# Half of the softmax sums of six attention steps move from ScalarE to VectorE

## The chip, the cores and the metric

The kernel runs on 1 core of one Trainium2 chip. The metric is the device time of one execution in microseconds (us); lower is better. Times of single engines and instructions come from one profiled execution.

## What is computed

A Flamingo-style layer over 16 sequences of 128 tokens with 512 channels: cross attention to a context of 128 tokens (16 query heads in 4 groups, RMS norm, rotary embedding, a causal mask), then a feed-forward net of 2048 hidden channels with an exact GELU. Both are added to `x` through a tanh gate.

```python
def reference(x, ctx_512, g_xattn, g_ffn, ...):
    x = x + tanh(g_xattn[0]) * xattn(layernorm(x), ctx_512, ctx_512, ...)
    x = x + tanh(g_ffn[0]) * ffn(layernorm(x), W0, bias0, W1, bias1)

# in xattn:
    scores = jnp.einsum('bgnqd,bgkd->bgnqk', qg, k) * scale
    scores = jnp.where(causal, scores, -1e30)
    attn = jax.nn.softmax(scores, axis=-1)
    out = jnp.einsum('bgnqk,bgkd->bgnqd', attn, v)
    return out @ w_out.T
# in ffn:
    D = jnp.dot(X.astype(jnp.float32), W0.T) + bias0
    D = jax.nn.gelu(D, approximate=False).astype(jnp.float16)
    E = jnp.dot(D.astype(jnp.float32), W1.T) + bias1
```

The softmax of a head is a 128x128 tile: the exponentials of one row are divided by their sum.

## The kernel before

Each engine has its own program, written out by hand, and semaphores tie them together. The work goes in steps: step `s` (0 to 15) is the attention of sequence `s`, with the end of sequence `s - 1` in it (values applied, output projection, residual). From step 5 (`EARLY`) on, each step is cut into 8 places, `place = PLACES * s + p`, and at each place TensorE also does one unit of the feed-forward net. This net works on groups of 4 sequences (512 tokens): 16 units of its first layer (`first_product`, L824, 8 matmuls of 128x512 each, into one of two PSUM banks) and then 16 of the second (`second_product`, L841). So first-layer units stand beside the attention of steps 5, 6, 9, 10, 13 and 14, second-layer units beside steps 7, 8, 11, 12 and 15. After step 16 the last group's 32 units run alone.

In a step beside the first layer, from step 6 on, TensorE's order is: transposes of queries and keys (L721, L723), transposes of the previous sequence's probabilities (L744), unit of place 0, scores (L762), values (L777), unit of place 1, projection (L787), unit of place 2, units 3 to 7. A unit writes the bank that the unit two before it used, so it waits for `hidden_rounded`: ScalarE must have read that unit's result (`activate`, L436, a GELU of 128x512 with a bias column). Unit 3 waits for the GELU of unit 1.

ScalarE's order in such a step: copies, GELU of place 0, a table load for Exp (L440: the load and a one-element ACTIVATE), 16 exponentials (L410), a table load for Gelu, the GELUs of places 1 to 7. Step 5 differs: there the 16 exponentials come first, and the GELUs of places 0 and 1 follow them; unit 2 waits for that of place 0. An exponential reads and writes one head's 128x128 fp32 tile in `probs`, takes its bias from the column `minus_max`, and with `accum_out` also gives the row sums to a column of `prob_sum`; the trace shows this as two instructions, ACTIVATE and ACTIVATION_READ_ACCUMULATOR. It waits for `masked`, which VectorE counts up head by head (`mask_and_max`, L531).

VectorE's order around it (from step 6): widen place 0's hidden tile to fp32r (`widen`, L600), normalise the next sequence, mask groups 0 and 1, copy `mixed`, mask groups 2 and 3, reciprocal of the first 8 sums (`invert(s, 0)`, L541), `moments` of sequence s + 2 (L496 to L509), `add_residual` (L559, waits for the projection), reciprocal of the last 8 sums (`invert(s, 1)`), `x2_statistics` (L564 to L568), widen of places 1 and 2, `normalise_x2` (L575, waits for GpSimd's inverse root), widen of places 3 to 7. Three fp16 hidden tiles form a ring (`H16_RING`), so the GELU of a place waits until the tile of three places before is widened: that of place 4 for the widen of place 1.

GpSimd multiplies the exponentials by the reciprocals (`scale_probs`, L339, one call for each group of 4 heads; groups 0 and 1 after `invert(s, 0)`, 2 and 3 after `invert(s, 1)`). The result is first needed by the transposes at the start of the next step. In steps 5 and 6 GpSimd and VectorE also split the second layer's weights (L344, L585).

Of the kernel before, what the change touches and what calls it, by code (L numbers as in the profile page):

```python
# [7 lines left out]
P = 128  # L8
SEQS = 16
D = 512  # L10
HEADS = 16
GROUPS = 4
PER_GROUP = HEADS // GROUPS
# [20 lines left out]
PLACES = 8  # L34
# [13 lines left out]
ALU = mybir.AluOpType  # L48
ACT = mybir.ActivationFunctionType
# [7 lines left out]
def first_unit(place):  # L57

    n = place - FIRST_PLACE
    return (n // UNITS, n % UNITS) if 0 <= n < FFN_GROUPS * UNITS and n % UNITS < FC else None  # L60
# [11 lines left out]
def x_transposes(s):  # L72

    slots = {0: (3, 2), 1: (2, 4), 2: (1, 6), 3: (1, 4)}
    return [(j, slots[j % TILES][1]) for j in range(TILES, SEQS) if j + slots[j % TILES][0] == s]

def x_transposed_before(s):
    return TILES + sum(len(x_transposes(r)) for r in range(s))

def after(eng, semaphore, value):
    if value > 0:
        eng.wait_ge(semaphore, value)

def build(nc, x, ctx, g_xattn, g_ffn, q_norm_w, k_norm_w, w_out_t, w0_t, bias0_in, w1_t, bias1_in, cos_in, sin_in, out):
    stack = ExitStack()
    with stack:
        def sem(name):  # L90
            return stack.enter_context(nc.semaphore(name))

        def sb(name, shape, dt=FP32):
            return stack.enter_context(nc.sbuf_tensor(name, shape, dt))
# [28 lines left out]
        probs = sb("probs", [P, HEADS * P])  # L123
# [14 lines left out]
        minus_max = sb("minus_max", [P, HEADS])  # L138
        prob_sum = sb("prob_sum", [P, HEADS])
# [48 lines left out]
        scored = sem("scored")  # L188
        masked = sem("masked")
        exped = sem("exped")  # L190
        inverted = sem("inverted")
        scaled = sem("scaled")
        probs_transposed = sem("probs_transposed")
# [27 lines left out]
        def probs_of(s):  # L221
            return probs_odd if s < EARLY and s % 2 else probs
# [166 lines left out]
        def _(act):  # L389
# [16 lines left out]
            def exponentials(s, groups):  # L406
                for h in range(groups[0] * PER_GROUP, (groups[-1] + 1) * PER_GROUP):
                    act.wait_ge(masked, HEADS * s + h + 1)
                    row = probs_of(s)[:, h * P:(h + 1) * P]
                    nc.scalar.activation(row, row, ACT.Exp, bias=minus_max[:, h:h + 1], scale=-1.0,  # L410
                                         accum_out=prob_sum[:, h:h + 1]).then_inc(exped, 1)

            def cast_w0(f):
                act.wait_ge(w0_raw_landed[f], 16)
# [39 lines left out]
            for s in range(EARLY):  # L454
                if s:
                    copy_probs(s - 1, 2)
                exponentials(s, (0, 1, 2))
                copy_queries(s + 1)
                exponentials(s, (3,))
                copy_probs(s, 0)  # L460
                copy_probs(s, 1)
                for f in W0_CASTS.get(s, ()):
                    cast_w0(f)
                if s >= 2:
                    copy_x(s - 2)
            copy_probs(EARLY - 1, 2)
            copy_x(TILES - 1)
            for s in range(EARLY, SEQS + 1):
                place = PLACES * s
                if s > EARLY:  # L470
                    if s < SEQS:
                        copy_queries(s)
                    copy_probs(s - 1, 0)
                    copy_probs(s - 1, 2)
                    activate(place)
                    if s < SEQS and first_unit(place):
                        load_table(ACT.Exp, 2 * s)
                if s < SEQS:
                    exponentials(s, (0, 1, 2, 3))
                if first_unit(place + 1):  # L480
                    load_table(ACT.Gelu, 2 * s + 1)
                if s == EARLY:
                    activate(place)
                for p in range(1, PLACES):
                    activate(place + p)
                    for j, behind in x_transposes(s):
                        if p == behind:
                            copy_x(j)
# [4 lines left out]
        def _(dve):  # L493
# [29 lines left out]
            def mask_and_max(s, groups):  # L523
                for g in groups:
# [4 lines left out]
                    for n in range(PER_GROUP):  # L529
# [3 lines left out]
                            in1=causal[:, :], scale=-1.0, scalar=3.0e38, op0=ALU.add, op1=ALU.min,  # L533
                            accum_out=minus_max[:, h:h + 1]).then_inc(masked, 1)

            def invert(s, half):
                heads = slice(half * HEADS // 2, (half + 1) * HEADS // 2)
                dve.wait_ge(exped, HEADS * s + (half + 1) * HEADS // 2)

                after(dve, scaled, GROUPS * s)  # L540
                nc.vector.reciprocal(inv_sum[:, heads], prob_sum[:, heads]).then_inc(inverted, 1)  # L541
# [80 lines left out]
            n = QK // HD  # L622
# [19 lines left out]
            for s in range(EARLY):  # L642
                normalise(s + 1)
                if s:
                    copy_probs(s - 1, 3)
                mask_and_max(s, (0, 1))
                if s:
                    copy_mixed(s - 1)
                mask_and_max(s, (2, 3))
                invert(s, 0)  # L650
                moments(s + 2)
                if s >= 2:
                    normalise_x2(s - 2)
                if s:
                    add_residual(s - 1)
                invert(s, 1)
                if s:
                    x2_statistics(s - 1)
                for f in W0_SUBS.get(s, ()):
                    split_w0(f)  # L660
            normalise_x2(TILES - 1)
            for s in range(EARLY, SEQS + 1):
# [13 lines left out]
                if s < SEQS:  # L676
                    mask_and_max(s, (2, 3))
                    invert(s, 0)
# [27 lines left out]
        def _(pe):  # L706
            def transpose_qk(s):
                pe.wait_ge(roped, s + 1)
                if s <= EARLY:

                    to_q, to_k = ps_scores[0], ps_scores[1]
                    after(pe, masked, HEADS * s - 2 * PER_GROUP)
                else:

                    to_q, to_k = ps_mixed, ps_proj
                    pe.wait_ge(mixed_copied, s - 1)
                    pe.wait_ge(residual_added, s - 1)
                    pe.wait_ge(x_copied, x_transposed_before(s))
                for n in range(PER_GROUP):
                    cols = slice(n * P, (n + 1) * P)  # L720
                    last = nc.tensor.transpose(to_q[:, cols], qk_cos[:, cols], ident[:, :])  # L721
                last.then_inc(q_transposed, 1)
                nc.tensor.transpose(to_k[:, 0:P], qk_cos[:, D:QK], ident[:, :]).then_inc(k_transposed, 1)  # L723
# [42 lines left out]
            def apply_values(s):  # L766

                if s < EARLY:
                    after(pe, x_copied, s - 1 if s < EARLY - 1 else TILES)
                    keep_busy(ps_mixed, 2)  # L770
                if s == SEQS - 1:
                    pe.wait_ge(x_copied, x_transposed_before(SEQS))
                for g in range(GROUPS):
                    pe.wait_ge(probs_copied[g], s + 1)
                for g in range(GROUPS):
                    rows = slice(g * HD, (g + 1) * HD)
                    last = nc.tensor.matmul(ps_mixed[rows, :], ctx_ring[:, s % X_RING, rows], probs_t[:, g, :],  # L777
                                            start=True, stop=True)
                last.then_inc(values_applied, 1)
# [145 lines left out]
```

## Time and profile before

| | us |
|---|---|
| median of 3 runs | 445.58 (445.27 to 445.69) |
| profiled execution, its own time | 443.96 |
| span of the profile | 442.0 |

| engine | busy us | share | instructions |
|---|---|---|---|
| PE (TensorE matmul) | 405.0 | 92% | 2284 |
| DVE (VectorE) | 247.1 | 56% | 945 |
| ACT (ScalarE) | 217.2 | 49% | 708 |
| POOL (GpSimd) | 177.0 | 40% | 185 |

Busy shares are means over the whole span. Two instructions of one engine may overlap: the listed duration of one runs until its result is written, and the next may start before that, so start-to-start distance, not duration, tells what one costs its engine. The ends of matmuls are modelled.

### The profile page before, as it was taken

How to read it: one execution, taken by the hardware profiler on the slowest of the kernel's cores; microseconds unless marked ns; L12 is line 12 of the kernel's file. 1: busy time of each engine (PE TensorE's matmuls, PEld its weight loads, DVE VectorE, ACT ScalarE, POOL GpSimd, SP SyncE).
4: the chain of work that ended last, by engine and by line, in shares of the span. 5: the costliest groups of instructions: out<-in, count | busy, mean ns of one | idle time of the engine just before them, and what ended most of it. 6: DMA issues, size and time to landing. Idle time of an engine off the chain costs nothing.

```text
span 442.0 us, 7131 instructions
## 1 busy us (share of the span) xinstructions
PE 405.0 (92%) x2284; PEld 291.4 (66%) x2284; DVE 247.1 (56%) x945; ACT 217.2 (49%) x708; POOL 177.0 (40%) x185
## 2 busy tenths in 40 slices
PE   6489888899993989999999999999999999999996
PEld 2356545758572567776758686857677777888884
DVE  5787889756936747566483837484645333222111
ACT  2676867664842515276675625194857311233000
POOL 4667878654742924426081707162430400000000
PEclk9599999999998899999999999999999999999998
DMA  6995234451205011134737021036543000484001
GB/s 197 334 344 211 73 140 173 155 211 52 91 1 176 16 55 54 50 106 145 236 106 229 2 78 32 24 120 198 185 158 128 25 24 24 153 281 163 24 24 47
DMA packets 28212, 53.51 MB, mean 121 GB/s; under 512 B 3088, under 2 KB 13456, under 8 KB 28048
## 3 DMA queue, kind: packets, MB, share of 16 engines
q1 hardware_dynamic: 27456, 52.97, 36.1%
q8 instruction: 18, 0.29, 0.3%
q10 hardware_dynamic: 720, 0.10, 0.1%
q14 instruction: 18, 0.15, 0.1%
HBM read 40.48 MB, written 12.58 MB: 120 GB/s over the span
## 4 chain that ended last, share of the span: by engine, by line
PE 65%; ACT 14%; DVE 9%; POOL 4%; issue 4%; DMA 2%; SPq 0%; DVEq 0%; POOLq 0%
PE bank L841 27%; PE bank L824 22%; ACT probs L410 8%; PE bank L787 7%; PE bank L744 4%; ACT L440 3%; DVE w_split L580 2%; ACT hidden L436 2%; PE bank L762 2%; PE bank L777 2%; DVE w_split L585 1%; PE bank L721 1%; POOL probs L339 1%; DVE probs_t L548 1%; DMA ctx_ring<-in_ctx 1%
## 5 line engine op out<-in xcount | busy, mean ns | idle before, releaser
L841 PE MATMUL bank<-w_split,hidden 128*128 128x512 f32 x512 | 129.8, 405 | 1.6 <-DVE w_split L585 1.6
L841 PEld LDWEIGHTS bank<-w_split,hidden 128*128 128x128 f32 x512 | 94.3, 188 | 31.4 <-issue 11.1
L410 ACT ACTIVATE probs<-probs,minus_max 128x128 f32<-128x128 f32 x224 | 86.5, 388 | 30.1 <-DVE minus_max L531 30.1
L824 PE MATMUL bank<-x_t,w_ring 128*128 128x512 f32 x384 | 93.1, 398 | 3.3 <-ACT hidden L436 3.3
L824 PEld LDWEIGHTS bank<-x_t,w_ring 128*128 128x128 f32 x384 | 71.2, 188 | 24.5 <-issue 5.3
L436 ACT ACTIVATE hidden<-bank,bias 128x512 f16<-128x512 f32 x64 | 43.2, 685 | 66.2 <-PE bank L824 66.2
L339 POOL TENSOR_TENSOR probs<-probs,inv_sum 128x512 f32<-128x512 f32 x56 | 59.7, 1087 | 29.2 <-DVE inv_sum L541 29.0
L600 DVE CAST hidden<-hidden 128x512 fp32r<-128x512 f16 x64 | 31.5, 501 | 71.4 <-ACT hidden L436 71.3
L328 POOL TENSOR_TENSOR qk_cos<-qk_normed,rope_cos 128x640 f32<-128x640 f32 x15 | 23.3, 1554 | 110.5 <-DVE qk_normed L520 110.5
L787 PE MATMUL bank<-w_out,mixed_t 128*128 128x512 f32 x128 | 58.4, 599 | 4.7 <-DVE mixed_t L554 4.5
L531 DVE CUSTOM_DVE_ANT_0 probs<-bank,causal 128x128 f32<-128x128 f32 x224 | 49.3, 286 | 10.4 <-PE bank L762 10.4
L610 DVE TENSOR_TENSOR ffn<-bank,bias 128x512 f16<-128x512 f32 x16 | 11.0, 689 | 64.0 <-PE bank L841 64.0
L787 PEld LDWEIGHTS bank<-w_out,mixed_t 128*128 128x128 f32 x128 | 23.6, 189 | 33.7 <-issue 23.0
L410 ACT ACTIVATION_READ_ACCUMULATOR probs<-probs,minus_max 128x1 f32 x224 | 42.0, 188 | 0.0
L423 ACT ACTIVATE x_t<-bank 128x512 fp32r<-128x512 f16 x16 | 9.6, 597 | 55.7 <-PE bank L799 55.7
L824 PE MATMUL bank<-x_t,w_split 128*128 128x512 f32 x128 | 31.4, 398 | 2.1 <-ACT hidden L436 1.5
L824 PEld LDWEIGHTS bank<-x_t,w_split 128*128 128x128 f32 x128 | 23.6, 188 | 10.4 <-ACT hidden L436 2.7
L762 PE MATMUL bank<-k_t,q_t 32*128 32x128 f32 x512 | 20.6, 302 | 8.9 <-DVE probs_t L548 8.0
L744 PE MATMUL bank<-ident,probs 128*128 128x128 f32 x224 | 28.7, 275 | 0.0
L744 PEld LDWEIGHTS bank<-ident,probs 128*128 128x128 f32 x224 | 26.0, 142 | 1.6 <-issue 0.2
L762 PEld LDWEIGHTS bank<-k_t,q_t 32*128 32x128 f32 x512 | 17.4, 203 | 13.6 <-issue 12.6
L331 POOL TENSOR_TENSOR qk_sin<-qk_normed,rope_sin 128x320 f32<-128x320 f32 x30 | 25.5, 872 | 0.0
(70 smaller groups left out, 465.5 us busy)
## 6 DMA issues: line engine op xcount, KB each, us to landing
w_ring<-w_split_out SPq DMA_DIRECT2D x48, 512.0 KB, 4.3
w_raw<-in_w_t SPq DMA_DIRECT2D x32, 256.0 KB, 5.2
w_split_out<-w_split SPq DMA_DIRECT2D x16, 512.0 KB, 3.4
x_ring<-in_x SPq DMA_DIRECT2D x16, 256.0 KB, 3.5
out<-x_ring SPq DMA_DIRECT2D x16, 256.0 KB, 2.0
ctx_ring<-in_ctx SPq DMA_DIRECT2D x16, 64.0 KB, 4.1
w_out<-in_w_out_t SPq DMA_DIRECT2D x1, 1024.0 KB, 7.5
norm_w<-in_q_norm_w SPq DMA_DIRECT2D x1, 256.0 KB, 3.9
```

Source lines behind the costliest of these rows:

```text
L328: nc.gpsimd.tensor_tensor(qk_cos[:, :], qk_normed[:, :], rope_cos[:, :], ALU.mult)\
L331: nc.gpsimd.tensor_tensor(turned[:, :, h, :], halves[:, :, 1 - h, :], table[:, :, h, :], ALU.mult)\
L339: nc.gpsimd.tensor_tensor(rows, rows, inv_sum[:, g * PER_GROUP:(g + 1) * PER_GROUP].unsqueeze(2) .to_broadcast([P, PER_GROUP, P]), ALU.mul ...
L410: nc.scalar.activation(row, row, ACT.Exp, bias=minus_max[:, h:h + 1], scale=-1.0, accum_out=prob_sum[:, h:h + 1]).then_inc(exped, 1)
L436: nc.scalar.activation(hidden16[:, n % H16_RING, :], ps_ffn[f % 2][:, :], ACT.Gelu, bias=bias0[:, f:f + 1]).then_inc(hidden_rounded, 1)
L531: nc.vector.tensor_tensor_reduce(out=probs_of(s)[:, h * P:(h + 1) * P], in0=ps_scores[g][:, n * P:(n + 1) * P], in1=causal[:, :], scale=-1 ...
L600: nc.vector.tensor_copy(hidden[:, f, :], hidden16[:, n % H16_RING, :]).then_inc(hidden_ready, 1)
L744: last = nc.tensor.transpose(bank[:, n * P:(n + 1) * P], probs_of(s)[:, h * P:(h + 1) * P], ident[:, :])
L762: last = nc.tensor.matmul(ps_scores[g][:, cols], q_t[rows, cols], k_t[rows, :], start=True, stop=True)
L787: last = nc.tensor.matmul(ps_proj[:, :], mixed_t[:, n * P:(n + 1) * P], w_out[:, n, :], start=(n == 0), stop=(n == PER_GROUP - 1))
L824: last = nc.tensor.matmul(ps_ffn[f % 2][:, :], halves[:, cols], x_t[:, k, :], start=(k == 0 and half == 0), stop=(k == KC - 1 and half == 1))
L841: last = nc.tensor.matmul(ps_ffn[t % 2][:, :], hidden[:, f, t * P:(t + 1) * P], w_split[:, f, half * D:(half + 1) * D], start=(f == 0 and ...
```

## The change

In the six steps beside the first layer (5, 6, 9, 10, 13, 14) the exponentials of head groups 2 and 3 (the last 8 of 16 heads) are written without `accum_out`. VectorE sums each of these two groups with one `tensor_reduce` over a 128x4x128 view of `probs`, ahead of the second reciprocal, which then also waits for both sums (a new semaphore `added_up`). All other steps stay as they were.

```diff
+def sums_apart(s):
+
+    return (2, 3) if s < SEQS and first_unit(PLACES * s + 2) else ()
...
+        added_up = sem("added_up")
...
-                    nc.scalar.activation(row, row, ACT.Exp, bias=minus_max[:, h:h + 1], scale=-1.0,
-                                         accum_out=prob_sum[:, h:h + 1]).then_inc(exped, 1)
+                    if h // PER_GROUP in sums_apart(s):
+                        nc.scalar.activation(row, row, ACT.Exp, bias=minus_max[:, h:h + 1], scale=-1.0)\
+                            .then_inc(exped, 1)
+                    else:
+                        nc.scalar.activation(row, row, ACT.Exp, bias=minus_max[:, h:h + 1], scale=-1.0,
+                                             accum_out=prob_sum[:, h:h + 1]).then_inc(exped, 1)
...
+            def add_up(s):
+                for g in sums_apart(s):
+                    dve.wait_ge(exped, HEADS * s + (g + 1) * PER_GROUP)
+                    nc.vector.tensor_reduce(prob_sum[:, g * PER_GROUP:(g + 1) * PER_GROUP],
+                                            probs[:, g * D:(g + 1) * D].rearrange("p (n k) -> p n k", k=P),
+                                            mybir.AxisListType.X, ALU.add).then_inc(added_up, 1)
+                if sums_apart(s):
+                    dve.wait_ge(added_up, sum(len(sums_apart(r)) for r in range(s + 1)))
+
             def invert(s, half):
+                if half:
+                    add_up(s)
```

How this stands on the engines: on ScalarE in step 9, before, between the GELU of place 0 and the GELU of place 1 (one row of exponentials is 16 of them, each with its sum):

```order
L436 ACTIVATE hidden<-bank,bias 128x512 [waits hidden_summed]
L440 ACT_TABLE_LOAD
L440 ACTIVATE table_slots<-tanh_gates 128x1
L410 ACTIVATE probs,prob_sum<-probs,minus_max 128x128 [waits masked] x16
L440 ACT_TABLE_LOAD
```

and with the change:

```order
L446 ACTIVATE hidden<-bank,bias 128x512 [waits hidden_summed]
L450 ACT_TABLE_LOAD
L450 ACTIVATE table_slots<-tanh_gates 128x1
L420 ACTIVATE probs,prob_sum<-probs,minus_max 128x128 [waits masked] x8
L417 ACTIVATE probs<-probs,minus_max 128x128 [waits masked] x8
L450 ACT_TABLE_LOAD
```

Nothing changed its place there; the last 8 lost `prob_sum` as an output. On VectorE in step 9, before, from the residual to the widen of places 3 to 7:

```order
L559 SCALAR_TENSOR_TENSOR x_ring<-bank,tanh_gates,x_ring 128x512 [waits projected]
L541 RECIPROCAL inv_sum<-prob_sum 128x8 [waits scaled,exped]
L564 BN_STATS x_sums<-x_ring 128x6 [waits residual_added]
L566 BN_AGGR x_moments<-x_sums 128x2 [waits x2_summed]
L568 TENSOR_SCALAR x_radicand<-x_moments 128x1 [waits x2_aggregated]
L600 CAST hidden<-hidden 128x512 [waits hidden_rounded] x2
L575 TENSOR_SCALAR x_normed<-x_ring,x_moments,x_rnorm 128x512 [waits x_transposed,x2_rnorm_made]
```

and with the change:

```order
L580 SCALAR_TENSOR_TENSOR x_ring<-bank,tanh_gates,x_ring 128x512 [waits projected]
L549 TENSOR_REDUCE prob_sum<-probs 128x4 [waits exped] x2
L562 RECIPROCAL inv_sum<-prob_sum 128x8 [waits scaled,exped,added_up]
L585 BN_STATS x_sums<-x_ring 128x6 [waits residual_added]
L587 BN_AGGR x_moments<-x_sums 128x2 [waits x2_summed]
L589 TENSOR_SCALAR x_radicand<-x_moments 128x1 [waits x2_aggregated]
L621 CAST hidden<-hidden 128x512 [waits hidden_rounded] x2
L596 TENSOR_SCALAR x_normed<-x_ring,x_moments,x_rnorm 128x512 [waits x_transposed,x2_rnorm_made]
```

Two reductions now stand between the residual and the second reciprocal; everything behind them keeps its order.

## Rows read from the trace of the kernel before

**Rows 1.** The waits of TensorE and others: who waited, total us, times, longest.
```profile
PE bank L762 <- DVE probs_t L548: 8.0, 2, 7.2
...
PE bank L824 <- ACT hidden L436: 4.7, 6, 0.9
```
**Rows 2.** The chain of waits in step 9: start us, us, what.
```profile
196.29 4.29 ACT probs L410 x23
...
203.88 0.68 ACT hidden L436
...
204.60 9.37 PE bank L824 x40
```
**Rows 3.** Timeline of PE in step 9, and in steps 5 and 6 the projection and the stall.
```profile
198.23 3.70 PE L787 MATMUL bank<-w_out,mixed_t 128*128 128x512 f32 x8
...
91.79 3.59 PE L787 MATMUL bank<-w_out,mixed_t 128*128 128x512 f32 x8
96.24 2.11 PE L824 MATMUL bank<-x_t,w_split 128*128 128x512 f32 x8 [0.85 <-ACT hidden L436]
...
116.40 3.60 PE L787 MATMUL bank<-w_out,mixed_t 128*128 128x512 f32 x8
...
122.44 2.79 PE L824 MATMUL bank<-x_t,w_split 128*128 128x512 f32 x11 [0.61 <-ACT hidden L436]
```
**Rows 4.** The chain in step 11, beside the second layer, without such a stall.
```profile
270.21 3.43 PE bank L787 x8
```
**Rows 5.** Timeline of ACT in step 9: first and last exponential, the last two reads.
```profile
196.19 0.39 ACT L410 ACTIVATE probs<-probs,minus_max 128x128 f32<-128x128 f32 x1
...
201.88 0.19 ACT L410 ACTIVATION_READ_ACCUMULATOR probs<-probs,minus_max 128x1 f32 x1
201.97 0.39 ACT L410 ACTIVATE probs<-probs,minus_max 128x128 f32<-128x128 f32 x1
202.26 0.19 ACT L410 ACTIVATION_READ_ACCUMULATOR probs<-probs,minus_max 128x1 f32 x1
202.47 1.28 ACT L440 ACT_TABLE_LOAD   x1
```
**Rows 6.** L410 in step 9: durations in ns, least/median/most.
```profile
L410 ACT ACTIVATE probs<-probs,minus_max x16: 385/387/388, 196.2 to 202.0; 128x128 f32<-128x128 f32 x16
```
**Rows 7.** A pair of GELUs back to back in step 9: timeline, then durations.
```profile
203.88 1.25 ACT L436 ACTIVATE hidden<-bank,bias 128x512 f16<-128x512 f32 x2
...
L436 ACT ACTIVATE hidden<-bank,bias x2: 668/672/677, 203.9 to 204.4; 128x512 f16<-128x512 f32 x2
```
**Rows 8.** A key copy and the copy behind it on ACT, step 9.
```profile
190.88 0.27 ACT L397 ACTIVATE k_t<-bank 128x128 f32<-128x128 f32 x1
191.03 0.61 ACT L404 ACTIVATE probs_t<-bank 128x512 f32<-128x512 f32 x1
```
**Rows 9.** Groups of instructions on DVE: line, shapes, count, busy us, mean ns.
```profile
L531 DVE CUSTOM_DVE_ANT_0 probs<-bank,causal 128x128 f32<-128x128 f32 x224 | 49.3, 286 | 10.4 <-PE bank L762 10.4
...
L580 DVE TENSOR_TENSOR w_split<-w_raw,w_split 128x512 fp32r<-128x512 f32 x16 | 15.5, 1020 | 0.0
...
L564 DVE BATCH_NORM_STATS2 x_sums<-x_ring 128x6 f32<-128x512 f32 x16 | 10.9, 682 | 0.0
```
**Rows 10.** Timeline of DVE and ACT in step 9, behind the second reciprocal.
```profile
204.57 1.52 DVE L600 CAST hidden<-hidden 128x512 fp32r<-128x512 f16 x2 [0.72 <-ACT hidden L436]
...
208.56 0.69 ACT L436 ACTIVATE hidden<-bank,bias 128x512 f16<-128x512 f32 x1 [1.12 <-PE bank L824]
```
**Rows 11.** The same in step 5.
```profile
99.88 1.64 DVE L600 CAST hidden<-hidden 128x512 fp32r<-128x512 f16 x2
...
102.01 0.69 ACT L436 ACTIVATE hidden<-bank,bias 128x512 f16<-128x512 f32 x1 [1.13 <-PE bank L824]
```
**Rows 12.** GpSimd's scaling in step 9, and the next step's first transpose of probabilities on PE.
```profile
203.44 2.03 POOL L339 TENSOR_TENSOR probs<-probs,inv_sum 128x512 f32<-128x512 f32 x2
...
214.34 1.91 PE L744 MATMUL bank<-ident,probs 128*128 128x128 f32 x16
```

## The prediction, made before the changed kernel ran

> **What bounds the kernel now.** TensorE is busy for 92% of the span, so I first asked where it waits, and for whom. The view of waits has one entry for the place of this change: six times a first-layer unit waited for a GELU of ScalarE, 4.7 us in all [rows 1]. There are six steps beside the first layer, so it is once in each. The chain of waits shows what is behind it. In step 9 it leaves TensorE, runs through the exponentials, then the table load for Gelu, then the GELU of place 1, and comes back to TensorE at 204.60 [rows 2]. From the first exponential to this GELU ScalarE never idles, so what is taken off the exponentials there comes off the end, as long as TensorE itself could have been ready earlier.
>
> How much earlier is the first bound. The idle time listed for PE understates it, since a matmul's listed end overlaps the next one's start. I use start-to-start distances from places without the stall: a projection takes 3.43 us [rows 4], and five units in a row take 9.37, so one is 1.87 [rows 2]. In step 9 the projection starts at 198.23 [rows 3]; unit 3 could follow unit 2 at 198.23 + 3.43 + 1.87 = 203.53, and starts at 204.60: 1.07 us of room. Step 6: 116.40 + 5.30 = 121.70 against 122.44, room 0.74. Step 5 (unit 2 waits there, right behind the projection): 91.79 + 3.43 = 95.22 against 96.24, room 1.02. Steps 10, 13 and 14 repeat step 9.
>
> **The change, part by part.**
>
> *Eight sum reads fewer on ScalarE, each step.* In step 9 the 16 exponentials start 196.19 to 201.97 [rows 5], so each costs 5.78 / 15 = 0.385 us. The read has a row of 0.19, but that isn't what it costs: it starts 0.29 behind its exponential, and the next exponential 0.09 behind the read. What does an exponential cost without a read? The trace has none, so I bound it. Its own duration is 0.387 [rows 6]. If the next had to wait for that end, the spacing would stay at 0.385 and nothing be gained. But ACTIVATEs overlap: two GELUs with a bias column, durations 0.668 and 0.677, take 1.25 together [rows 7], so the second starts 0.095 before the first ends. The other end is the key copy: 0.27 long, the next starts 0.15 behind it [rows 8], an overlap of 0.12, perhaps without a bias column. So the spacing is 0.385, 0.292 or 0.267. I take 0.292: the GELU has the same kind of operands, and this is also where the read started behind its exponential. The gain is 0.093 for each of the 7 spacings between the last 8 heads: 0.65 us.
>
> Behind the last exponential the table load waits for the engine to be empty: before, it comes 202.47 - 201.97 = 0.50 behind the start of that exponential, 0.02 behind the read's end. Without a read it comes 0.387 + 0.02 = 0.41 behind it: 0.09 more. **Sum: 0.74 us a step** off ScalarE's chain (ends: 0.09 with no overlap, 0.92 with the key copy's).
>
> In steps 9, 10, 13 and 14 and in step 5 the room (1.07, 1.02) is more, and in step 6 it is 0.74, just as much. So all of it reaches TensorE: 6 x 0.74 = **4.4 us**. VectorE's masks, which each exponential waits for, don't cut it: even the whole duration of one, 0.286, is under 0.292 [rows 9].
>
> *Two reductions and a wait more on VectorE.* No `tensor_reduce` stands in the trace. The nearest row is the statistics pass, which also reads 512 fp32 columns from SBUF and writes a few: 0.68 [rows 9]; the dearest 128x512 row of VectorE is the weight split at 1.02. So two cost 1.4 us (up to 2.0), the wait for them under 0.1. They lie behind the residual and delay the second reciprocal and all behind it by about 1.4 us. Who waits for that:
> - GpSimd's scaling of groups 2 and 3 ran at 203.44 to 205.47; the next step's transposes start at 214.34 [rows 12]. Even with TensorE 0.7 earlier, more than 6 us are left.
> - The widen of places 1 and 2, and through the ring of three the GELU of place 4. In step 9 VectorE had been ready at 204.57 - 0.72 = 203.85 and waited for the GELU until then [rows 10]. Now it starts them at 203.85 + 1.4 = 205.25, while the GELU of place 4 moves from 208.56 to 207.8: over 2 us of slack. Step 5 is the tight one: the pair of widens ran at 99.88 to 101.52, the GELU of place 4 at 102.01 [rows 11]. The chain ahead of them starts 0.74 earlier there too (it begins with the widen of place 0), so they start at 99.88 - 0.74 + 1.4 = 100.5, the first is done at 101.3, and the GELU wants to start at 101.27. It may slip by some hundredths. That costs nothing: unit 6, the one that needs it, starts four units behind unit 2, at 96.24 + 4 x 1.87 = 103.7, and this GELU ended at 102.70, so some 1.0 us of cover lies behind it. If the cover went, each further us on VectorE would be one on TensorE.
> - `normalise_x2` waits for GpSimd, which waits for the later scaling; its transposes come a step or more later, and the widen of place 3 behind it is wanted only by the GELU of place 6. No cost.
>
> *Steps 5 and 6 also carry the weight splits*, with a stall of 7.2 us at the end of step 6 [rows 1]. It starts from the last GELU of the step, and the DMAs in it are released by splits that move along. I cost it at nothing: it shifts as a whole.
>
> **Sum.** The profiled execution would go from 443.96 to 439.5. It lies 1.6 us under the median of the runs, and I move the median by the same: 445.58 - 4.4 = **441.2 us**, 1.0%. About 0.2% (0.9 us) is what a measurement of this kernel can tell from no change.
>
> **A rule weighed.** The Trainium skill, page "ScalarE: Activation LUTs", section on what ACT_TABLE_LOAD costs, gives an overlap of about 93 ns for back-to-back ACTIVATEs; this trace agrees for the GELU pair (0.095). The same page's rules for kernel authors budget about 0.3 us plus 0.83 ns for each element for one ACTIVATE, which is 0.41 for 128 columns whether it is summed or not; taken as a spacing, an estimate by it leaves no gain at all. The trace has a spacing under the duration for the pair, and I follow the trace.
>
> **Rivals.**
>
> *The read costs nothing (5%).* If an exponential must end before the next of its kind starts, the read rode along for free. For it: spacing 0.385 and duration 0.387 are nearly equal. Against it: the GELU pair, and the 0.09 between read and next exponential, which looks like a slot of its own. Then only the tail's 0.09 is won in each step, 0.5 us: 445.0, no change by measurement.
>
> *More than forecast (within the range).* With the key copy's overlap each step wins 0.92, cut to 0.74 in step 6: 5 x 0.92 + 0.74 = 5.3, so 440.2.
>
> *Only part of the steps, or part of each (5%, mostly in the range).* If the room is only what PE's idle shows, 0.6 to 0.85, step 6 gives 0.61 and the others 0.74: 4.3, hardly less. If step 5 or 6 gives its gain back in the weight-split stall, 3.7 or 3.0 are left: 441.9 to 442.6.
>
> *VectorE becomes the bound (2%), slower.* The reductions may be dear, if the 4-segment view is slow or GpSimd holds the memory. The point from which it decides: in step 9 the widen of place 1 must start about 0.43 before the GELU of place 4 plus its cover, 207.8 + 1.0 - 0.43 = 208.4; without the pair it could start at 203.85, so the pair may take 4.5 us. In step 5, counted the same way with the 0.8 that a widen takes there, it may take 101.27 + 1.0 - 0.8 - 99.14 = 2.3. Past those points each us stalls TensorE; the gain of 0.74 is used up at 5.2 and 3.0 us, and in the sum over six steps at about (5 x 5.2 + 3.0) / 6 = 4.8 us, 2.4 us for each reduction. With 2.8 each, 5.6 the pair, six steps lose 6 x (5.6 - 4.8) = 4.8 us: 450.4. Against it: no 128x512 row of VectorE is over 1.02. The Trainium skill, "VectorE: DVE Perf Modes", rules for kernel authors, speaks against this change: it calls `tensor_reduce` on a hot path the slowest VectorE operation and expects one element a cycle; no run before shows it.
>
> **How the numbers follow.** Forecast and its neighbours at either side 88%; the rest as above. The range, 440.0 to 442.5, holds the cheapest spacing at its low end (440.2, less 0.2 for the runs' spread) and the loss of one or nearly two steps at its high end; it leaves out the case without gain and the slower one, and a little of the partial ones. Faster by over 0.2%: 0.92. Within 0.2%: 0.06. Slower: 0.02.
>
> **What would show it.** In the profile after: (1) the last 8 exponentials of steps 5, 6, 9, 10, 13 and 14 start every 0.29 us, 48 reads are gone, and the table load follows 0.41 behind the last one's start; (2) the six waits of first-layer units for a GELU shrink from 4.7 us to about 1; unit 3 in step 9 starts 5.6 us behind the projection instead of 6.37; (3) two reductions of about 0.7 us each, and the second reciprocal 1.4 us later than the residual's end; (4) no GELU of places 4 to 7 waits for a widen long enough for TensorE to wait too. The forecast is wrong if the spacing stays near 0.385, if a new wait of a unit for ScalarE or VectorE appears, or if the stall at the end of step 6 grows.

## The result, and the profile after

The changed kernel took 439.41 us, median of 4 executions (438.84 to 439.57), against 445.63 us for the kernel before (445.27 to 446.25), run beside it: ratio 0.9866, 95% interval 0.9838 to 0.9894, or 6.2 us faster. The forecast was 4.4 us and 441.2, its range 440.0 to 442.5, so the direction was right and the time lay below the range. The profiled execution took 438.84 us, 5.1 less than that of before. All medians here are of executions at the usual clock: one below, of 682.75 us at a mean granted clock of 0.56, is left out.

| | before | after |
|---|---|---|
| profiled execution, us | 443.96 | 438.84 |
| span, us | 442.0 | 437.1 |
| ACT busy, instructions | 217.2, 708 | 213.3, 660 |
| DVE busy, instructions | 247.1, 945 | 255.9, 957 |

Start with step 9, which the forecast was worked out from. The timeline of ScalarE, after: start us, us, engine, line, instruction.

```profile
194.16 0.39 ACT L420 ACTIVATE probs<-probs,minus_max 128x128 f32<-128x128 f32 x1
...
197.15 0.19 ACT L420 ACTIVATION_READ_ACCUMULATOR probs<-probs,minus_max 128x1 f32 x1
197.24 2.43 ACT L417 ACTIVATE probs<-probs,minus_max 128x128 f32<-128x128 f32 x8
199.70 1.28 ACT L450 ACT_TABLE_LOAD   x1
```

Eight exponentials without sums take 2.43 us together. One lasts 0.389 (its median there), so they start every (2.43 - 0.389) / 7 = 0.292 us, where those with sums start every 0.385 [rows 5]. From the first exponential to the table load it was 6.28 us and is 5.54: 0.74 less, the forecast's sum to the hundredth. The Trainium skill, "ScalarE: Activation LUTs", section on what ACT_TABLE_LOAD costs, gives an overlap of about 93 ns for back-to-back ACTIVATEs; here it is 0.389 - 0.292 = 0.097.

The same on TensorE: its timeline in step 9 (projection, then units 2 to 5), and the view of waits.

```profile
196.19 3.70 PE L808 MATMUL bank<-w_out,mixed_t 128*128 128x512 f32 x8
199.33 6.88 PE L845 MATMUL bank<-x_t,w_ring 128*128 128x512 f32 x26
```

```profile
PEld bank L824 <- ACT hidden L436: 7.7, 6, 1.7
```

```profile
PEld bank L845 <- ACT hidden L446: 3.2, 6, 0.9
```

```profile
199.70 1.28 ACT L450
...
201.82 4.39 PE bank L845 x18
```

The first of the two PEld rows (TensorE's weight load) is from the kernel before, the other from the changed one. The last two rows are of the chain of waits. Unit 3 starts 201.82 - 196.19 = 5.63 us behind the projection, against 6.37 before [rows 2, 3] and 5.6 forecast. The idle of matmuls before these units is gone from the list of waits [rows 1]; what is left stands at the weight load, 3.2 us where it was 7.7: 4.5 less over six steps. The chain still runs through ScalarE there, so ScalarE still ends last, by 0.3 us.

VectorE, in step 9 and in step 5: the two reductions, and in step 5 the pair of widens and the GELU of place 4 that the forecast called tight.

```profile
200.60 1.27 DVE L549 TENSOR_REDUCE prob_sum<-probs 128x4 f32<-128x512 f32 x2
...
97.83 1.27 DVE L549 TENSOR_REDUCE prob_sum<-probs 128x4 f32<-128x512 f32 x2
...
100.23 1.70 DVE L621 CAST hidden<-hidden 128x512 fp32r<-128x512 f16 x2
```

```profile
101.12 0.69 ACT L446 ACTIVATE hidden<-bank,bias 128x512 f16<-128x512 f32 x1 [1.12 <-PE bank L845]
```

The pair takes 1.27 us (forecast 1.4). The tight GELU waited for TensorE, not for a widen. So the steps looked at did what was forecast. Where are the other 0.7 us of the trace and 1.8 us of the medians?

### The profile page after: what moved, and what is told of

Its sections match the earlier page's. It is cut to its first block, busy times and chain, and to the rows that moved or that the text cites. A ratio compares the mean times of both kernels' runs of the same rounds, so it can differ in the third digit from the quotient of the medians.

```text
span 437.1 us, 7095 instructions
## 1 busy us (share of the span) xinstructions
PE 405.4 (93%) x2284; PEld 291.3 (67%) x2284; DVE 255.9 (59%) x957; ACT 213.3 (49%) x660; POOL 178.5 (41%) x185
## 4 chain that ended last, share of the span: by engine, by line
PE 68%; ACT 12%; DVE 10%; POOL 4%; issue 4%; DMA 2%; SPq 0%; DVEq 0%; ACTq 0%; POOLq 0%
PE bank L862 27%; PE bank L845 23%; PE bank L808 8%; PE bank L765 4%; ACT probs L420 3%; ACT L450 3%; ACT probs L417 2%; DVE w_split L601 2%; PE bank L798 2%; PE bank L783 2%; ACT hidden L446 2%; DVE w_split L606 2%; PE bank L742 1%; POOL probs L345 1%; DVE probs_t L569 1%
## 5 line engine op out<-in xcount | busy, mean ns | idle before, releaser
L420 ACT ACTIVATE probs<-probs,minus_max 128x128 f32<-128x128 f32 x176 | 68.0, 388 | 27.5 <-DVE minus_max L541 27.5
L345 POOL TENSOR_TENSOR probs<-probs,inv_sum 128x512 f32<-128x512 f32 x56 | 60.7, 1104 | 33.2 <-DVE inv_sum L562 33.1
L621 DVE CAST hidden<-hidden 128x512 fp32r<-128x512 f16 x64 | 34.2, 545 | 55.9 <-ACT hidden L446 55.8
L420 ACT ACTIVATION_READ_ACCUMULATOR probs<-probs,minus_max 128x1 f32 x176 | 33.0, 188 | 0.0
L783 PE MATMUL bank<-k_t,q_t 32*128 32x128 f32 x512 | 19.8, 293 | 8.4 <-DVE probs_t L569 7.6
L783 PEld LDWEIGHTS bank<-k_t,q_t 32*128 32x128 f32 x512 | 16.8, 196 | 13.4 <-issue 12.3
```

The costliest lines, as they stand in the source:

```text
L345: nc.gpsimd.tensor_tensor(rows, rows, inv_sum[:, g * PER_GROUP:(g + 1) * PER_GROUP].unsqueeze(2) .to_broadcast([P, PER_GROUP, P]), ALU.mul ...
L621: nc.vector.tensor_copy(hidden[:, f, :], hidden16[:, n % H16_RING, :]).then_inc(hidden_ready, 1)
L783: last = nc.tensor.matmul(ps_scores[g][:, cols], q_t[rows, cols], k_t[rows, :], start=True, stop=True)
```

## Experiments

Medians below are compared with executions of the kernel before that ran beside them on the same chip. The profiles are read by stretches, from the scores of one step (L762 before, L783 after) to those of another. The stretch from step 8's scores to step 11's holds steps 9 and 10, that from 12 to 15 holds steps 13 and 14; from 6 to 7 holds step 6 and the weight-split stall.

### The same kernels again, and the change in parts

The kernel before, unchanged.

> The kernel before, unchanged, for a second profile. The change won 5.1 us between the two profiled executions, 6.2 us between the medians, where 4.4 was forecast. Theory A (the six steps give 0.74 each; what is over comes from the weight-split stall at the end of step 6, whose length depends on when its DMAs are issued): this profile shows the stall at 11.35 us from the last GELU of step 6 (131.85) to the scores of step 7 (143.20), as the first did, and six waits of about 0.75 us. Theory B (executions of the same kernel differ there, and the first profile caught a short one): the same stretches differ by 0.5 us or more from the first profile. Median 445.6, by both.

444.65 us against 444.19, ratio 1.0003 (0.9988 to 1.0018); both theories expected 445.6. In its profile the stall, from the last GELU of step 6 to the scores of step 7, takes 142.52 - 131.57 = 10.95 us, against 11.35 in the first, and the stretch from 7 to 8 takes 28.37 against 27.60. So the stall's length is not fixed, as theory A had it, and the difference behind the stall is over theory B's 0.5.

```profile
131.85 0.70 ACT hidden L436
...
143.20 2.09 PE bank L762 x32
```

```profile
131.57 0.70 ACT hidden L436
...
142.52 2.09 PE bank L762 x32
```

Then the change in four steps only, and in two only:

```diff
-    return (2, 3) if s < SEQS and first_unit(PLACES * s + 2) else ()
+    return (2, 3) if s in (9, 10, 13, 14) else ()
```

> The change in steps 9, 10, 13 and 14 only. Theory A: 4 x 0.74 = 3.0 us under before, 442.6, and nothing over it, since the stall of step 6 isn't touched. Theory B (the surplus belongs to no step): about 4.2 under before, as the surplus follows the share of the change.

441.27 against 444.19, ratio 0.9933 (0.9909 to 0.9957): 2.9 us, theory A's value.

```diff
+    return (2, 3) if s in (5, 6) else ()
```

> The change in steps 5 and 6 only. Theory A: 2 x 0.74 = 1.5 from the exponentials and the whole surplus of 1.8, 3.3 under before: 442.3. Theory B: 1.5 and a third of the surplus, 2.1 under before: 443.5.

443.27 (eleven executions) against 444.19, ratio 0.9983 (0.9965 to 1.0001): 0.9 us by the medians, neither 3.3 nor 2.1. Both parts together give 3.8, with no surplus anywhere: theory A's second half, that steps 5 and 6 hold it, fell. Its trace shows the two steps themselves shorter as forecast, and 0.5 to 1.2 us given back in 7 to 8, a stretch that the change doesn't touch.

The change itself, twice more:

> The change itself once more, with more runs of both kernels. The first traces show six steps shorter by 0.74 each (4.4 us), the medians of 4 runs 6.2. Theory A (the change is worth 4.4; the rest is the spread of executions, which in the first comparison fell on one side): 4.2 to 4.9 us under before here. Theory B (something beyond the six steps also got shorter): 5.5 to 6.5 under before again.

440.29 against 443.75, ratio 0.992 (0.9903 to 0.9937): 3.5 us, under theory A's band, far from B's.

> The change a third time. So far the medians gave 6.2 and 3.5 us, the traces of the six steps 4.4 in every profile. What differs from profile to profile in kernels of either kind is the stretch from the scores of step 7 to those of step 8: 27.6 to 28.9 us, with TensorE's granted clock at 0.50 for 3 to 6 us of it, behind the weight-split stall. Theory A (the surplus and the shortfall are that spread): 3.5 to 5.5 us under before again. Theory B (a real part of 1 to 2 us beside the six steps): 5.5 or more.

439.61 against 443.96, ratio 0.9911 (0.9888 to 0.9934): 4.35 us, in theory A's band, which was wider this time.

So three comparisons of the same two kernels gave 6.2, 3.5 and 4.35 us. The change had 439.41, 440.29 and 439.61; the kernel before 445.63, then 444.19, 443.75 and 443.96. The first comparison's surplus lies mostly in the kernel before, whose first four executions (445.27 to 446.25) lay at and above the upper end of what it later showed: 443.03 to 446.0 over 56 executions, only 11 of them over 445.

### VectorE's part

The reductions and their wait left out, so that the reciprocals of the last 8 heads in the six steps read old sums:

```diff
             def invert(s, half):
-                if half:
-                    add_up(s)
```

> The change without VectorE's two reductions and the wait for them: the last 8 sums of the six steps are left out (the reciprocals read old sums). Both theories: the adding lies beside other work, so this is as fast as the change, 439.4 within 0.5 us. If the adding costs something after all, in step 5 above all, it is faster by that. If VectorE's 1.4 us a step were on the path, it would be up to 8 us faster.

439.85 against 444.19, ratio 0.9907 (0.9881 to 0.9933): 4.3 us, as the change itself. The medians could not tell a few tenths; the late steps' stretches (table below) are no shorter than with the adding either. The adding is hidden.

The adding kept, and ScalarE's sums kept too:

```diff
-                    if h // PER_GROUP in sums_apart(s):
+                    if False:
```

> VectorE adds as in the change, ScalarE keeps its sums for all 16 heads. Both theories: the whole gain is the reads on ScalarE, so this is the time of before, within 0.5 us. If it is slower than before, VectorE's part has a price that the change's gain hides; if it is faster, the gain isn't the reads.

443.51 against 443.75, ratio 0.9997 (0.9982 to 1.0012): no difference. In its profile the waits of first-layer units stand at 4.8 us again. So the gain is the reads on ScalarE.

Each reduction four times:

```diff
                     dve.wait_ge(exped, HEADS * s + (g + 1) * PER_GROUP)
+                    for extra in range(3):
+                        nc.vector.tensor_reduce(spare_sum[:, s, g - 2, extra, :],
+                                                probs[:, g * D:(g + 1) * D].rearrange("p (n k) -> p n k", k=P),
+                                                mybir.AxisListType.X, ALU.add)
```

> Each of the two reductions done four times (three into spare columns), about 5.0 us for what was 1.3. The limit worked out ahead was 4.5 us for a pair in step 9 and 2.3 in step 5: then steps 6, 9, 10, 13 and 14 lose 0.5 each and step 5 loses 2.7, 5 us together, and the kernel is back at before (445) with waits of first-layer units behind the widen of place 1. If VectorE has more cover than that: as fast as the change.

446.57 against 443.75, ratio 1.0062 (1.0039 to 1.0086): 2.8 us slower than before and 6.3 slower than the change; it was expected at the time of before, 5 over the change. Its eleven executions lie between 444.55 and 449.75, and the profiled one (444.76) is among the fastest, 5.9 us of span over that of the change. The rival that ended slower is real, only its price isn't paid by the change. Its waits, then the chain in step 5:

```profile
ACT hidden L447 <- DVE hidden L626: 22.7, 14, 4.4
```

```profile
103.49 0.53 DVE hidden L626
...
104.11 0.70 ACT hidden L447
104.81 0.04 issue
104.85 1.20 PE bank L850 x4
```

The GELU of place 4 now waits for the widen of place 1. In the timeline eight reductions take 4.83 us (97.55 to 102.38). Units start every 1.82 us, as the starts of the GELUs of places 3, 4 and 5 show in the profile of the change (99.31, 101.12, 102.94). Unit 6 starts at 104.85 where, four units behind unit 2 at 95.04, it could have at 102.3: 2.5 us lost, so step 5 bears about 2.3 us of adding, as worked out. In step 9 it starts at 211.19, three units behind unit 3 at 205.1 would be 210.6: 0.6 lost, so it bears 4.2, not 4.5. The first widen of the pair, the one waited for, took 0.53 there, not the 0.43 that I had put in; the units at 1.82 instead of 1.87 took another 0.15 of the cover.

### How much room is there

All 16 heads, with groups 0 and 1 added up ahead of the first reciprocal, and then three groups:

```diff
-    return (2, 3) if s < SEQS and first_unit(PLACES * s + 2) else ()
+    return (0, 1, 2, 3) if s < SEQS and first_unit(PLACES * s + 2) else ()
...
-            def add_up(s):
-                for g in sums_apart(s):
+            def add_up(s, half):
+                mine = [g for g in sums_apart(s) if g // 2 == half]
+                for g in mine:
...
-                if half:
-                    add_up(s)
+                add_up(s, half)
```

> All 16 heads of the six steps without sums on ScalarE; VectorE adds groups 0 and 1 ahead of the first reciprocal as well. ScalarE's chain is shorter by 15 x 0.093 + 0.09 = 1.49 us in steps 6, 9, 10, 13 and 14, but TensorE's room is 1.07 there, and 0.74 in step 6; in step 5 the first 8 exponentials end before the masks of the last 8, so 0.74 as before. If the room is the cap: 4 x 1.07 + 2 x 0.74 = 5.8 under before, 1.3 under the change. If VectorE's 1.3 us more a step lies on a path: slower than the change. If the room were not a cap: 8 under before.

> Groups 1, 2 and 3 without sums on ScalarE (12 of 16 heads). ScalarE's chain is shorter by 11 x 0.093 + 0.09 = 1.11 us; TensorE's room was measured at 1.07 to 1.12 us a step with all groups. So steps 9, 10, 13 and 14 give as much as with all 16: two steps between the scores of 7 and 11 in 69.2 us instead of 69.9. If the gain went by the number of reads alone, all groups would have to be 0.37 a step better than three.

All groups: 438.05 against 443.75, ratio 0.9875 (0.9854 to 0.9895), 5.7 us where 5.8 was expected. Three groups: 438.05 against 443.96, ratio 0.9868 (0.9846 to 0.989), 5.9 us. In the traces 8 to 11 takes 69.14 and 69.19, against 69.91 for the change and 71.38 before: (71.38 - 69.14) / 2 = 1.12 us a step, where the room was worked out at 1.07. (The expectation calls this stretch 7 to 11; it is that from 8 to 11.) Three groups give what four give, so TensorE is the bound then. The chain of three groups in step 9 no longer touches ScalarE:

```profile
191.90 1.10 PE bank L783 x32
193.00 1.00 PE bank L798 x8
194.00 2.04 PE bank L845 x8
196.04 0.04 issue
196.08 3.70 PE bank L808 x8
199.78 6.44 PE bank L845 x28
```

### Where the spread comes from

Stretches of the profiles, in us, each the difference of two starts of scores in the chain of waits (the first column is the start of step 6's scores):

| profile | start to 6 | 6 to 7 | 7 to 8 | 8 to 11 | 12 to 15 |
|---|---|---|---|---|---|
| before | 112.35 | 30.85 | 27.60 | 71.38 | 71.37 |
| before, again | 112.04 | 30.48 | 28.37 | 71.43 | 71.39 |
| both sum | 112.11 | 30.20 | 28.13 | 71.42 | 71.38 |
| steps 5 and 6 only | 111.33 | 29.76 | 28.85 | 71.43 | 71.39 |
| the other four only | 112.03 | 30.45 | 27.87 | 69.90 | 69.89 |
| after | 111.46 | 29.70 | 27.61 | 69.91 | 69.89 |
| after, again | 111.24 | 29.86 | 28.52 | 69.96 | 69.94 |
| after, third | 113.23 | 29.49 | 28.49 | 70.02 | 69.91 |
| after, without adding | 111.18 | 29.58 | 28.28 | 70.10 | 69.94 |
| after, with filled stall | 111.21 | 29.80 | 25.95 | 70.03 | 69.93 |
| all groups | 113.10 | 29.24 | 28.59 | 69.14 | 69.18 |
| all groups, filled stall | 111.25 | 29.62 | 26.77 | 69.13 | 69.14 |

The last two columns repeat within about 0.2 us for each kind: from the first profile of before to the first of after the four late steps are worth 1.47 + 1.48 = 2.95, and 2.7 to 3.0 in any other pair of profiles without and with it (all groups aside). The column 7 to 8, with the stall not filled, goes from 27.60 to 28.85 and doesn't ask whether the change is in. Windows of 3 us from the scores of step 7, for the profile after and the one of steps 5 and 6 only; the columns are stretch, length, busy us of PE, PEld, DVE, ACT and POOL (instructions), granted clock, DMA share, GB/s.

```profile
138.16:141.16 3.00, 0.00 (x1) 0.03 (x1) 3.00 (x5) 0.00 (x0) 0.51 (x1) 0.50 0.74 203
141.16:144.16 3.00, 3.00 (x40) 2.00 (x40) 1.25 (x9) 0.41 (x3) 2.42 (x3) 0.50 0.30 114
144.16:147.16 3.00, 3.00 (x18) 1.86 (x11) 3.00 (x24) 3.00 (x17) 2.92 (x4) 0.98 0.00 0
```

```profile
138.09:141.09 3.00, 0.00 (x0) 0.03 (x1) 3.00 (x5) 0.00 (x0) 0.52 (x1) 0.50 0.68 200
141.09:144.09 3.00, 3.00 (x40) 2.00 (x40) 1.25 (x9) 0.40 (x3) 2.41 (x3) 0.50 0.31 118
144.09:147.09 3.00, 3.00 (x13) 1.73 (x6) 3.00 (x24) 3.00 (x17) 2.92 (x4) 0.50 0.00 0
```

TensorE has idled for 7 us, its granted clock is 0.50 (1.2 GHz of 2.4), and it comes back about 3 us after the work starts in one execution and about 6 us after in the other. To see if this is the spread, the stall was filled with 16 matmuls of 128x256 whose result nobody reads (`keep_busy`):

```diff
                 unit(place)
+                if s == EARLY + 2:
+                    pe.wait_ge(hidden_rounded, FC)
+                    keep_busy(ps_ffn[1], 16)
                 if EARLY < s < SEQS:
                     scores(s)
```

> The change, with 16 matmuls whose result is not used put into the stall of 7.2 us ahead of step 7's scores, into a PSUM bank that is free there. If the slow clock behind the stall is what differs between executions: the stretch from step 7's scores to step 8's falls to 27 us or less at a granted clock near 1.00, the kernel is 1 to 2.5 us faster than the change, and its runs lie closer together. If the spread comes from the DMAs instead: same time within 0.5 us and same spread.

437.08 against 443.96, ratio 0.9846 (0.9827 to 0.9866), 2.5 us faster than the change beside it. The same windows:

```profile
138.00:141.00 3.00, 3.00 (x14) 2.33 (x14) 3.00 (x5) 0.00 (x0) 0.52 (x1) 1.00 0.70 208
141.00:144.00 3.00, 3.00 (x45) 1.90 (x45) 2.16 (x17) 1.32 (x7) 2.41 (x3) 1.00 0.29 112
144.00:147.00 3.00, 3.00 (x11) 1.80 (x10) 3.00 (x22) 3.00 (x17) 2.92 (x4) 1.00 0.00 0
```

The clock stays at 1.00, 7 to 8 takes 25.95 us, and its four executions lie within 0.97 us (436.95 to 437.92), against 2.5 for the six of the change (439.17 to 441.69). The expected gain is there; on whether the narrower spread is more than four executions that agreed, the next run bears. All groups and the filled stall together:

> All 16 heads without sums on ScalarE and the 16 unused matmuls in the stall. If the two are independent: 1.3 from the first and 1 to 2.5 from the second under the change. If all groups' surplus over its forecast was the slow clock too: about the time of the one with the matmuls alone, less 1.3.

436.07 against 443.96, ratio 0.9821 (0.9798 to 0.9845): 7.9 us under before and 3.5 under the change. It beats every other kernel here by its median, if only by 1.0 us over the filled stall alone, where 1.3 was expected. But its five executions lie between 435.31 and 437.62, 2.3 us apart, nearly as far as the six of all groups without the filling (437.12 to 439.94). So filling the stall gives time and does not take the spread away.

The profile of the third run of the change shows a second place. It is 2.5 us longer than the first one of the change (spans 439.6 and 437.1), and 1.8 of this lies ahead of step 6's scores, 0.9 in the stretch from 7 to 8. One early projection makes 1.65 of the 1.8; from the chains, the third run and then the first:

```profile
45.90 5.35 PE bank L808 x8
```

```profile
45.80 3.70 PE bank L808 x8
```

TensorE's granted clock from 46 to 48 us is 0.50 in the third run and 1.00 in the first. In both, TensorE had matmuls for 1.9 of the 4 us before. The profile of all groups, the other one with a late start of step 6, has the same: the projection takes 5.29, the clock is 0.50. No run filled this place.

## Why the prediction was right or wrong

**What bounds the kernel: right.** ScalarE's exponentials ended last before each of the six units that waited, and a step's gain went straight to TensorE.

**The reads: right.** Spacing 0.292, 0.74 us a step. By the columns above the late four steps are worth 0.735 each. In step 6, from the scores to the last GELU, it was 131.85 - 112.35 = 19.50 and is 130.23 - 111.46 = 18.77: 0.73. In step 5 unit 2 starts 95.33 - 91.63 = 3.70 us behind the projection instead of 4.45: 0.75. Sum 2.94 + 0.73 + 0.75 = 4.4, as forecast.

**The room: right.** 1.07 worked out, 1.12 measured, by two experiments.

**The adding is hidden: right.** 1.27 us for a pair, nothing on the path. The limits were 2.3 and 4.2 us against 2.3 and 4.5 worked out; in step 9 the cost of a widen beside other work was off. The claim that no 128x512 row of VectorE is over 1.02 holds for the means of groups only: a widen of the pair in step 5 took 1.26 in the trace of before.

**Costing the stall at nothing, as it "shifts as a whole", and "I move the median by the same": here it failed.** The time came out 1.8 us under the forecast. 0.7 of it is between the two profiled executions: 5.1 where 4.4 was summed. Of that, 0.4 is the stall itself, 11.35 us in the profile of before and 10.93 in that of after (143.20 - 131.85, 141.16 - 130.23); as the unchanged kernel had 10.95 in its second profile, this is no effect of the change. The other 1.1 is the median of before: it lay 1.6 over its profiled execution, that of after only 0.6 over its own.

The steps behind the stall shift, but their length is not a constant: 7 to 8 alone swings by 1.25 us between profiles, and an unchanged kernel by 3 us between executions. I took one profiled execution and three times that agreed within 0.4 us as the spread of the kernel, and allowed 0.2 us for it in the range. The three executions were not typical: further ones of the kernel before had medians 1.4 to 1.9 us lower. A range of the six steps' price plus and minus 2 us would have held all three comparisons (6.2, 3.5, 4.35). That the sum of 4.4 met the third nearly to the hundredth is in part luck, as the same two kernels also gave 3.5.

**The rivals.** That the read is free: excluded by the spacing. More by overlap: 0.097, not 0.12. VectorE the bound: true from 2.3 us of adding in step 5 and 4.2 in step 9, where the change has 1.27. Its price was put too low: by the prediction's sum a pair of 4.8 us would only have used up the gain, and one of 4.83 ended 2.8 us slower than before by the medians and 1.0 by the spans of the profiles. The Trainium skill, "VectorE: DVE Perf Modes", rules for kernel authors, calls `tensor_reduce` the slowest VectorE operation; on this trace one takes 0.678 for 512 fp32 columns, no more than the statistics pass (0.682) [rows 9].

**What stays open.** Why the kernel before was slower in the first comparison than in the three later ones can't be told. Nine of its 56 later executions had a mean granted clock of 0.971 and took 445.1 to 445.8 us, all others a higher clock and mostly less than 445; its first four lie in that upper group or above it by their times, but their clocks are not on record. The clock's return behind the stall explains the stretch from 7 to 8: the unit of place 1 takes 2.06 us where that stretch is 27.61, 2.80 where it is 28.49 and 3.15 where it is 28.85. It is one part of the spread. The slow projection at 45.9 us is another, 1.6 us in two profiles, and the filled stall leaves both this and 0.8 us between the two profiles that have it (25.95 and 26.77 at a clock of 1.00). How the spread divides among these no run shows.

## What to carry to other kernels

The sum that an ACTIVATE gives on the side isn't free: it cost 0.093 us of ScalarE's time for each, half of what its row shows, and it is worth moving only where ScalarE ends last and the adding engine has slack. Cap the gain by the room of the engine that waits, from start-to-start distances; past it (12 heads of 16 here) further moves gave nothing. And before giving a range, ask for the spread of the kernel itself: where TensorE idles for microseconds, what follows takes one of several times, as its granted clock is back sooner or later, whatever the change.

## What the runs showed of the hardware

- An exponential of 128x128 fp32 with a bias column starts every 0.385 us with its sum and every 0.292 without. A table load comes 0.50 behind the start of the last exponential with a sum, and (199.70 - 197.24 - 7 x 0.292 = 0.42) 0.42 without.
- TensorE's granted clock stays at 0.50 for about 3 us of work in some executions and about 6 in others, behind the same idle time of 7 us. Unused matmuls in the idle time kept it at 1.00 and were worth 2.5 us of the median.
- With the same work ahead, the granted clock at 46 to 48 us was 0.50 in one execution and 1.00 in another, and a projection took 5.35 us and 3.70.
- Reductions of 128x4x128 fp32 on VectorE start every 0.59 us and last 0.68. Widens (fp16 to fp32) of 128x512 took 0.43 mostly (median of 64); beside GpSimd's scaling single ones took 0.52, 1.19 and 1.26. That the scaling is the cause was not tested.
